# Decoder layer: new order of small steps on ScalarE, GpSimd and VectorE in the feed-forward part

## The diff under test

The input scales of tiles 8 to 15 are made in one group at tile 5, instead of tiles 8 to 11 at tile 1 and tiles 12 to 15 at tile 6. The turning of their reciprocals is done in one place, at tile 7. ScalarE's extra calls (`scale_y`, `late_norm`, `take_recips`) stand between the gelus and the square of a tile instead of behind the quantisation of the tile before, and the first pair moves from tile 0 to tile 1. GpSimd does `root_h` first in every tile, then `bias_acc`, then the quantisation of x of the tile three ahead.

```diff
@@ tensor
-                if t == 6:
+                if t == 7:
                     turn_recips(pe, 2)
-                if t == 9:
                     turn_recips(pe, 3)
@@ groups
-        PARTS = ((0, 8), (8, 12), (12, 16))
+        PARTS = ((0, TILES // 2), (TILES // 2, TILES))
@@ take_recips
-            act.wait_ge(s["r_turned"], max(j, 1) + 1)
+            act.wait_ge(s["r_turned"], j // 2 * 2 + 2)
@@ vector
                 if t == 1:
                     tail["x2_max"](B - 3)
-                    scales(dve, 1)
...
-                if t == 6:
+                if t == 5:
                     tail["x2_max"](B - 1)
-                    scales(dve, 2)
+                    scales(dve, 1)
@@ scalar
                 if live(t):
                     gelu(t, 0)
                     gelu(t, 1)
-                    square(t)
-                if t == 0:
-                    tail["round_o"]()
-                if live(t - 1):
-                    round_h(t - 1)
-                    cut_h(t - 1)
-                if t == 0:
+                if t == 1:
                     tail["scale_y"](B - 2)
                     tail["late_norm"](B - 3)
                 if t == 3:
...
-                if t == 6:
+                if t == 7:
                     take_recips(act, 2)
-                if t == 9:
                     take_recips(act, 3)
+                if live(t):
+                    square(t)
+                if t == 0:
+                    tail["round_o"]()
+                if live(t - 1):
+                    round_h(t - 1)
+                    cut_h(t - 1)
@@ gpsimd
             for t in range(0, TILES + 3):
+                if live(t):
+                    root_h(t)
+                    bias_acc(t)
                 if live(t + 3):
                     round_x(pool, t + 3)
                     cut_x(pool, t + 3)
-                if live(t):
-                    bias_acc(t)
-                    root_h(t)
```

## What the kernel has to compute

```python
def activation_quant(x):
    scale = 127.0 / jnp.clip(jnp.max(jnp.abs(x), axis=-1, keepdims=True), EPS, None)
    return jnp.clip(jnp.round(x * scale), -128.0, 127.0) / scale
...
def bitlinear(x, w, b):
    xq = activation_quant(x)
    wq = weight_quant(w)
    return jnp.einsum('bsd,fd->bsf', xq, wq) + b
...
h = bitlinear(x, w1, b1)                  # 512 -> 2048
h = jax.nn.gelu(h, approximate=False)
h = layernorm(h, gamma, beta)
return bitlinear(h, w2, b2)               # 2048 -> 512
...
x = _layernorm(x + _L0_xattn_ref(x, ...), axis=-1)
x = _layernorm(x + _L0_ffn_ref(x, ...), axis=-1)
```

## The kernel as it stood

| what | value |
|---|---|
| time, median of 3 | 1489.64 us (1488.54 to 1489.94) |
| the profiled execution's own time | 1488.55 us |
| its span | 1486.6 us |
| VectorE busy, 1380 to 1420 us | 37.74 of 40 us |
| ScalarE busy, 1380 to 1420 us | 33.55 of 40 us |
| GpSimd busy, 1380 to 1420 us | 32.53 of 40 us |
| TensorE busy, 1380 to 1420 us | 36.66 of 40 us |
| start of VectorE's mean, tiles 7, 8 and 13 | 1381.88, 1390.96 and 1440.40 us |
| granted TensorE clock, 1300 to 1340 us | 0.82 |
| granted TensorE clock, 1340 to 1380 us | 0.75 |

### Profiler output for the unedited kernel

One profiled execution on the slowest core, in us unless ns is written; L12 is line 12 of the kernel. 1 busy time (PEld: TensorE's weight loads), 2 busy tenths in 40 slices (PEclk: granted clock), 3 DMA queues, 4 the chain that ended last, 5 costly groups with the idle time before them and its releaser, 6 DMA issues.

```text
span 1486.6 us, 25475 instructions
## 1 busy us (share of the span) xinstructions
PE 1399.1 (94%) x8610; PEld 1093.4 (74%) x8610; DVE 1211.5 (81%) x1991; ACT 808.4 (54%) x1813; POOL 673.4 (45%) x760
## 2 busy tenths in 40 slices
PE   8999999999999999999999999979999999968986
PEld 6888888888888888888888888767777777422332
DVE  6888878888888888888888788735788889798996
ACT  6344544444445443555455455445555556668784
POOL 6534334335244334343433523362244443758784
PEclk9999999999999999999999999989999999987998
DMA  7301101101011010021012111230000004122433
GB/s 270 114 15 43 58 1 43 56 16 43 28 43 43 29 43 15 15 71 58 18 62 72 50 43 50 72 113 30 16 15 16 14 0 166 30 46 66 95 83 91
DMA packets 73478, 79.95 MB, mean 54 GB/s; under 512 B 46102, under 2 KB 46614, under 8 KB 72988
## 3 DMA queue, kind: packets, MB, share of 16 engines
q1 hardware_dynamic: 73372, 78.73, 17.3%
HBM read 59.83 MB, written 8.40 MB: 46 GB/s over the span
## 4 chain that ended last, share of the span: by engine, by line
PE 51%; DVE 29%; issue 10%; POOL 5%; ACT 2%; DMA 1%; DVEq 1%; SPq 0%; POOLq 0%; ACTq 0%
PE psum L344 10%; PE psum L346 9%; PE psum L345 9%; DVE rope_b L543 6%; PE psum L993 4%; PE psum L994 3%; PE psum L995 3%; DVE total_e L556 3%; DVE acc L586 3%; DVE p L552 3%; PE psum L388 3%; DVE s L524 2%; PE psum L1061 2%; PE psum L409 2%; DVE rope_a L543 2%
## 5 line engine op out<-in xcount | busy, mean ns | idle before, releaser
L776 POOL TENSOR_TENSOR qk<-rope_a,rope_b 128x512 f32<-128x512 f32 x128 | 176.9, 1382 | 550.7 <-DVE rope_b L543 550.7
L344 PE MATMUL psum<-x_hi,w_hi 128*128 128x512 f32 x512 | 209.6, 409 | 2.0 <-DVE x_lo L484 1.5
L346 PE MATMUL psum<-x_hi,w_lo 128*128 128x512 f32 x512 | 201.2, 393 | 0.0
L345 PE MATMUL psum<-x_lo,w_hi 128*128 128x512 f32 x512 | 200.2, 391 | 0.0
L543 DVE SCALAR_TENSOR_TENSOR rope_b<-psum,qk_bias,sin 64x512 f32<-64x512 f32 x256 | 192.0, 750 | 3.7
L642 ACT ACTIVATE e<-s 128x384 f32<-128x384 f32 x128 | 66.4, 519 | 230.1 <-DVE s L524 230.1
L524 DVE SCALAR_TENSOR_TENSOR s<-psum,tri 128x384 f32<-128x384 f32 x128 | 70.7, 553 | 120.8 <-PE psum L388 120.7
L344 PE MATMUL psum<-w_hi,x_hi 128*128 128x256 f32 x512 | 147.5, 288 | 1.2 <-DVE v L566 1.2
L345 PE MATMUL psum<-w_lo,x_hi 128*128 128x256 f32 x512 | 144.7, 283 | 0.0
L346 PE MATMUL psum<-w_hi,x_lo 128*128 128x256 f32 x512 | 144.6, 282 | 0.0
L656 ACT ACTIVATE e<-p 128x128 f32<-128x128 f32 x128 | 39.3, 307 | 185.4 <-DVE p L552 185.3
(11 more groups left out here) (190 smaller groups left out, 3804.3 us busy)
## 6 DMA issues: line engine op xcount, KB each, us to landing
stage<-w_self_dram SPq DMA_DIRECT2D x64, 256.0 KB, 2.8
w_raw<-w_ffn_dram SPq DMA_DIRECT2D x32, 512.0 KB, 3.6
acc<-x_dram SPq DMA_DIRECT2D x4, 1024.0 KB, 6.7
w_signs<-w_sign SPq DMA_DIRECT2D x16, 256.0 KB, 2.1
c_raw<-ctxT_dram SPq DMA_DIRECT2D x8, 512.0 KB, 3.5
xstage<-w_cross_dram SPq DMA_DIRECT2D x16, 256.0 KB, 3.0
w<-w_signs SPq DMA_DIRECT2D x2, 2048.0 KB, 12.1
out_dram<-yb SPq DMA_DIRECT2D x16, 256.0 KB, 2.1
```

What stands on the lines that cost most here:

```text
L344: pe.matmul(ps, ah, bh, start=n == 0, stop=False)
L345: pe.matmul(ps, ah, bl, start=False, stop=False)
L346: last = pe.matmul(ps, al, bh, start=False, stop=n == len(pairs) - 1)
L776: nc.gpsimd.tensor_tensor(qk[:, k % 2, which, :], rope_a[:, which, :], rope_b[:, which, :], ALU.add).then_inc(qk_ready, 1)
```

## Expected

VectorE was taken to set the pace in the last 200 us, at 9.1 us of unbroken work a tile. Gains of 4.7 + 0.5 + 0.5 - 0.6 = 5.1 us gave 1484.5 us, between 1479.5 and 1489.5.

## Timing with the edit

New time over old: 0.9974, so close to no change.

The kernel after took 1485.05 us (median of 7 runs, 1483.17 to 1486.43) against 1488.54 us before (7 runs, 1486.92 to 1490.41): ratio 0.9974, 95% interval 0.9963 to 0.9986, so 2.1 to 5.5 us faster. The profiled execution of after has a span of 1484.3 us, that of before 1486.6 us.

What follows compares the result with a forecast made beforehand.

Steps and rivals of the forecast that it cites:

- The joined scales: In the seam: the 6.2 us scales of group 1 join the later group, where eight columns cost what four did.
- ScalarE's order: In the seam: VectorE's gelu waits of 2.38 us (tile 1) and 3.78 us (tile 4) go; 4.7 us gained by tile 5.
- the seam's 12.3 us: Most the seam could gain: two gelu waits removed and the 6.2 us scales of group 1 joined to the later group.
- the give-back: Over half of 12.3 us lost again: GpSimd's six affine passes run to about 1311, tile 2's root and last batch's roots behind.
- Tiles 5 and 6: Term for the two tiles after the seam's first five: 0.5 us gained.
- The steady tiles: Root first removes a 0.48 us wait: period 9.89 to 9.8 us, 0.5 us saved over five tiles, 0.2 lost in each last three.
- The strongest way to slower: GpSimd's b2 pass meets every VectorE beta pass whole: 11 us lost, outweighing the seam, 1493 us; chance of slower 0.09.

## Afterwards

### Why the prediction was right in sum, and where its steps were wrong

The main cause of the 3.5 us: the change does two things that shorten the seam (the first seven tiles, which also finish cross-attention) and one that takes about half of it back. Read from VectorE's mean of tile 0 to the end, which leaves out what differs ahead of the feed-forward part, the kernel before took 200.68 us and the kernel after 195.25 us. With the input scales joined and neither ScalarE's paired calls nor GpSimd's order changed, it took 195.65 us, so the joined scales, together with the moves of ScalarE's late norm of tile 5 and copies of tile 7, gave 5.0 us. With ScalarE's calls moved as well, 190.46 us, another 5.2 us; that kernel ran in 1479.28 us. GpSimd's new order on top of both made it 195.25 us and 1485.05 us: it costs 4.8 us by the traces and 5.8 us by the medians. The parts do not add up independently: with GpSimd's new order in place, moving ScalarE's calls gave only 0.8 us (196.08 to 195.25 us). On the kernel before, GpSimd's new order was neutral (1489.30 us, ratio 1.0002, 0.9993 to 1.0012). ScalarE's calls were not moved without the joined scales.

The joined scales. The forecast was that the scales of tile 1, 6.2 us long, go, and that eight columns later cost what four did. Right: 2.31 us in tile 5.

ScalarE's order. The forecast was that VectorE's waits of 2.38 and 3.78 us for the gelu go, that over half of the seam's 12.3 us is given back because the root stands behind GpSimd's list, and that the square of tile 3 now waits for the roots of the last batch. The size was near, 4.7 us forecast by tile 5 and 5.05 us measured, and ScalarE did wait for those roots. But most of the give-back had another cause than the one named. It was forecast as if GpSimd's six affine passes made it, with the root of tile 2 behind them; they ran to 1318.73 us, not 1311, and VectorE did not wait for that root. GpSimd's new order made the larger part: with the old order put back, tile 0 to 5 took 60.55 us instead of 65.63. The new order put b2 and the quantisation of x, held by a beta pass, ahead of the last batch's roots, and ScalarE waited 5.24 us. With only these two roots moved back up, the kernel took 1480.36 us. That the size came out is luck in this part.

Tiles 5 and 6. 0.5 us was forecast, 2.9 us measured (25.28 against 22.35 us). The term was mis-sized: the scales took 2.31 us against 2.89 before, the beta passes of the two tiles 4.89 us against 5.80, and a wait of 1.06 us for the root of tile 5 went.

The steady tiles. This step failed. It said that b2 (GpSimd's adding of the bias) running into the start of VectorE's beta pass costs 0.3 us and the y pass (GpSimd's scaling of a finished tile) 0.5 us, for a period of 9.8 us and 0.5 us saved over five tiles. The period was 10.00 us against 9.89: the beta pass took 3.25 us instead of 2.35, so b2 cost 0.90 us, and the y pass cost the gamma pass nothing. The forecast had the two in the wrong places. The y pass, started 0.06 us ahead of the gamma pass, was the one held (2.88 us for 0.77), which put the root, and b2 behind it, straight against the beta pass. From tile 7 to the end the kernel lost 2.55 us where a net 0.1 us was forecast. Most of that, 1.75 us, fell in tiles 7 and 13 (9.08 to 10.00 and 9.18 to 10.01 us), where the kernel before had no wait for the root that could pay for the longer beta pass. With GpSimd's order put back alone the period was 9.89 us again and 1.75 us of the 2.55 came back; tile 7 stayed at 9.88 us, because it too had a wait for the root (0.47 us) and a gamma pass of 2.58 us by then; in the kernel before, behind the scales of tile 6, it had neither. With b2 behind the quantisation of x the period was 9.78 us in tiles 10 to 12.

The strongest way to slower named this meeting in every tile. It did happen in tiles 7 to 13, at 0.90 us, and in tile 3, at 1.0 us, but the price over those tiles did not outweigh the seam. The sum of that case does not hold: it counts 14 tiles and then three more, where there are 16; it sets a wait of 0.48 us against each of the 14, where only tiles 8 to 12 had it; and a loss of 11 us beside a seam gain of 5.2 us makes 1495 us, not 1493.

So the forecast of 1484.5 us came near the measured 1485.05 us by errors that met: the seam 2.8 us better by tile 7 than forecast, the tiles behind it 2.45 us worse, a starting value 1.1 us above the later median of the kernel before (1489.64 against 1488.54 us), and 1.9 us by which the gain in time (3.5 us) is smaller than the gain from tile 0 on (5.4 us).

What stays open: those 1.9 us. They have the size of the difference between the traces ahead of the feed-forward part: from VectorE's first residual sum to the mean of tile 0, 1215.72 us before and 1217.63 after. TensorE's mean granted clock from 940 to 980 us is 1.00 in the trace of before and 0.96 in that of each of the seven other kernels (0.83 against 0.87 from 980 to 1020, 1.00 against 0.96 from 1020 to 1060), over code that all of them share; below 1.00, a part of the stretch ran at the lower of the clock's two levels. It was read from one execution of each, not tested, so it may be chance of one execution or a cost of the edit.

### What to carry to other kernels

Where two engines keep each other out, removing one engine's wait can turn the wait into a longer instruction: compare the duration of an instruction with its own undisturbed value, not only the waits. Before putting a call at the head of an engine's list, look at what else on that list a third engine is waiting for; here two roots, 1.4 us together, were placed behind 4.7 us of other passes, and moving only them back up shortened tile 0 to 7 by 3.7 us. Changes that are bundled should be timed apart: the bundle was 3.5 us faster, and without one of its parts it was 9 us faster.

### What the runs showed of the hardware

Where one of VectorE's two-input passes over 2048 columns met a pass of GpSimd over 512 columns, one of the two kept its own duration and the other grew: beside b2 (1.27 us) the beta pass grew from 2.35 to 3.25 us, and beside the gamma pass (2.35 us) the y pass grew from 0.77 to 2.88 us. The Trainium skill, page "SBUF — State Buffer", section "SBUF: two separate sides", says that VectorE and GpSimd share a port pair which is an exclusive lock for a whole instruction, for a VectorE instruction with two SBUF inputs against a GpSimd one that reads SBUF. The traces agree with the lock. Which of the two is held cannot be told from starts in a trace that lie within 0.1 us: b2 won from 0.16 us ahead of a beta pass, but a GpSimd sum of the same shape also won when it began 0.01 us behind one (1309.96 against 1309.95 us, kernel before), while the y pass lost from 0.06 us ahead. VectorE's loss was about 0.2 us less than the overlap in three places: 0.90 us for 1.11 us (b2), 0.33 us for 0.55 us (the cut of x), 0.35 us for 0.56 us (the y pass). A GpSimd pass that was held grew by about 2 us whatever its length: a rounding of 0.69 us took 2.73 us behind a beta pass, a y pass of 0.77 us took 2.88 us behind a gamma pass, a b2 pass of 1.27 us took 3.31 us.

Small VectorE instructions grew far beyond their size: of the four-column scales of tile 1 four instructions took 1.10 to 1.22 us each while GpSimd ran 128x512 passes of 1.27 us, and the reciprocals between them kept 0.18 us; the eight-column ones of tile 5 took 0.17 to 0.49 us beside GpSimd's rounding and cut of x (0.69 and 0.64 us). That the passes cause it is read from their coincidence and was not tested.
